# Experts' combination weights: made from spread slot and probability rows in place of transposes

## The diff under test

The combination matrix is made in its transposed form. VectorE writes each token's slot number, less 0, 114 and 228, and its two probabilities side by side (`packed`, 128 tokens by 64 columns for eight batches). TensorE transposes that once an iteration, behind step 3, and ScalarE copies it to SBUF. One DMA writes the 64 rows of 128 values to DRAM, and a second reads them back to each of 114 partitions (`spread`, 64 x 128 values in each). From step 8 on, VectorE compares the slot rows with the partition's own number and multiplies by the probability row, one operation of 114 x 384 for each of a token's two choices, and GpSimd adds the two.

```diff
+        PARTS = 2 * NCH + 2
+        packed = core.sb("m_packed", [P, N, PARTS])
+        rows_of = core.sb("m_rows_of", [N * PARTS, P])
+        rows_at = nc.dram_tensor("m_rows_at", [N * PARTS, P], F32).ap()
+        spread = core.sb("m_spread", [CHUNK, N, PARTS, P])
...
         @block.sync
         def _(sp):
             with sp.Fori(1, core.loop_end, STEP) as i:
+                sp.wait_ge(sem["row"], i + STEP)
+                sp.dma_start(rows_at, rows_of[:]).then_inc(sem["rows_out"], 16)
+                sp.wait_ge(sem["rows_out"], i // (STEP // 16) + 16)
+                sp.dma_start(spread[:].rearrange("p b k t -> p (b k t)"),
+                             rows_at.rearrange("r t -> (r t)").unsqueeze(0).broadcast_to([CHUNK, N * PARTS * P])
+                             ).then_inc(sem["rows_in"], 16)
                 sp.wait_ge(sem["x_out"], i + STEP)
...
-                def turn_combine(n):
-                    pe.wait_ge(sem["comb"], i + BATCH * (n + 1))
-                    pe.wait_ge(sem["ct"], i + BATCH * n)
-                    for j in range(NCH):
-                        ins = pe.transpose(psum[0:CHUNK, 0, j * P:(j + 1) * P],
-                                           comb[:, n % 2, j * CHUNK:(j + 1) * CHUNK], core.ident)
-                    ins.then_inc(sem["ct_ps"], BATCH)
+                def turn_packed():
+                    pe.wait_ge(prob_chain.sem, i - 1 + STEP)
+                    pe.wait_ge(sem["row"], i)
+                    pe.transpose(psum[0:N * PARTS, 0, 0:P], packed[:].rearrange("p b k -> p (b k)"),
+                                 core.ident).then_inc(sem["row_ps"], STEP)
...
-                    if k % NF == NF - 1 and k < STEPS:
-                        turn_combine(k // NF)
+                    if k == 3:
+                        turn_packed()
...
-                def combine_copy(n):
-                    act.wait_ge(sem["ct_ps"], i + BATCH * (n + 1))
-                    act.copy(ct[:, n, :], psum[0:CHUNK, 0, 0:NCH * P]).then_inc(sem["ct"], BATCH)
+                def packed_copy():
+                    act.wait_ge(sem["row_ps"], i + STEP)
+                    act.copy(rows_of[:], psum[0:N * PARTS, 0, 0:P]).then_inc(sem["row"], STEP)
...
                     silu(k)
-                    if k % NF == 0 and k:
-                        combine_copy(k // NF - 1)
+                    if k == 3:
+                        packed_copy()
...
+            def combine(i):
+                for n in range(N):
+                    pool.wait_ge(sem["c2"], i + BATCH * (n + 1))
+                    pool.tensor_tensor(ct[:, n, :], ct[:, n, :], second[:], ALU.add).then_inc(sem["ct"], BATCH)
...
-                def combine(n):
-                    if n >= 2:
-                        dve.wait_ge(sem["ct_ps"], i + BATCH * (n - 1))
-                    c = comb[:, n % 2, 0:SLOTS]
-                    dve.tensor_scalar(c, core.slot, back[:, 0, n:n + 1], prob[:, 0, n:n + 1], ALU.is_equal, ALU.mult)
-                    dve.tensor_scalar(comb2[:], core.slot, back[:, 1, n:n + 1], prob[:, 1, n:n + 1], ALU.is_equal,
-                                      ALU.mult).then_inc(sem["c2"], BATCH)
-                    dve.wait_ge(sem["c2"], i + BATCH * (n + 1))
-                    dve.tensor_tensor(c, c, comb2[:], ALU.add).then_inc(sem["comb"], BATCH)
-                    dve.wait_ge(sem["comb"], i + BATCH * (n + 1))
+                def combine(n, part):
+                    chunks = lambda ap: ap.rearrange("p (j t) -> p j t", j=NCH)
+                    if n == 0 and part == 0:
+                        dve.wait_ge(sem["rows_in"], i // (STEP // 16) + 16)
+                    if part < 2:
+                        if part == 1 and n:
+                            dve.wait_ge(sem["ct"], i + BATCH * n)
+                        out = ct[:, n, :] if part == 0 else second[:]
+                        ins = dve.scalar_tensor_tensor(out=chunks(out), in0=spread[:, n, part * NCH:(part + 1) * NCH, :],
+                                                       scalar=number[0:CHUNK, 0:1],
+                                                       in1=bc(spread[:, n, 2 * NCH + part, :], 1, NCH),
+                                                       op0=ALU.is_equal, op1=ALU.mult)
+                        if part == 1:
+                            ins.then_inc(sem["c2"], BATCH)
...
                 for k in range(STEPS):
-                    if k == 1:
-                        combine(0)
-                    if k % NF == 0 and k:
-                        combine(k // NF)
+                    if k >= STEPS - 3 * N:
+                        combine((k - STEPS + 3 * N) // 3, (k - STEPS) % 3)
```

More of the change, by code:

```diff
@@ L2841, in moe @@
         sem = sems(core, "m", "xn xnT_ps xnT logit_ps logit top idx oh diff eexp prob count_ps used pos key "
-                              "disp xt_ps xt h_ps h g_ps z act o_ps oT comb ct_ps ct or_ps orow y_ps x_out c1 c2", "stored padded")
+                              "disp xt_ps xt h_ps h g_ps z act o_ps oT row_ps row ct or_ps orow y_ps x_out c1 c2", "stored padded rows_out rows_in number")
         ln = LayerNorm(core, "mln")
@@ L2855, in moe @@
         ex = core.sb("m_ex", [P, N])
-        prob = core.sb("m_prob", [P, 2, N])
+        PARTS = 2 * NCH + 2
+        packed = core.sb("m_packed", [P, N, PARTS])
+        backs = packed[:, :, 0:2 * NCH].rearrange("p b (k j) -> p k j b", j=NCH)
+        prob = packed[:, :, 2 * NCH:PARTS].rearrange("p b k -> p k b")
+        rows_of = core.sb("m_rows_of", [N * PARTS, P])
+        rows_at = nc.dram_tensor("m_rows_at", [N * PARTS, P], F32).ap()
+        spread = core.sb("m_spread", [CHUNK, N, PARTS, P])
+        number = core.sb("m_number", [P, 1])
         pos = core.sb("m_pos", [P, 2, N])
@@ L2859, in moe @@
         key = core.sb("m_key", [P, 2, N])
-        back = core.sb("m_back", [P, 2, N])
         disp = core.sb("m_disp", [P, 2, SLOTS])
-        comb = core.sb("m_comb", [P, 2, SLOTS + PAD])
-        comb2 = core.sb("m_comb2", [P, SLOTS])
+        second = core.sb("m_second", [CHUNK, NCH * P])
         xt = core.sb("m_xt", [P, E, N, K])
@@ L3066, in iteration @@
                     slots_copy(i + STEP, 0)
-                combine_copy(N - 1)
                 def rows_copy(n):
@@ L3093, in _ @@
         def _(pool):
-            pool.memset(comb[:, :, SLOTS:], 0.0)
             pool.memset(o_all[:, N * SLOTS:], 0.0).then_inc(sem["padded"], 1)
-            with pool.Fori(1, core.loop_end, STEP) as i:
+            def combine(i):
+                for n in range(N):
+                    pool.wait_ge(sem["c2"], i + BATCH * (n + 1))
+                    pool.tensor_tensor(ct[:, n, :], ct[:, n, :], second[:], ALU.add).then_inc(sem["ct"], BATCH)
+            for s in range(STREAMS):
+                ln.rsqrt(pool, 1, s)
+            with pool.Fori(1, core.loop_end - STEP, STEP) as i:
                 for s in range(STREAMS):
-                    ln.rsqrt(pool, i, s)
+                    ln.rsqrt(pool, i + STEP, s)
+                combine(i)
+            combine(core.loop_end - 1)
         @block.vector
@@ L3154, in keys @@
                 link(dve.tensor_tensor(key[:], key[:], over[:], ALU.add))
-                ins = dve.scalar_tensor_tensor(out=back[:], in0=pos[:], scalar=float(K - 1), in1=idxf[:], op0=ALU.min, op1=ALU.add)
+                link(dve.scalar_tensor_tensor(out=backs[:, :, 0, :], in0=pos[:], scalar=float(K - 1), in1=idxf[:], op0=ALU.min,
+                                              op1=ALU.add))
+                for j in range(1, NCH):
+                    ins = dve.tensor_scalar(backs[:, :, j, :], backs[:, :, 0, :], float(-j * CHUNK), None, ALU.add)
                 chain.last(dve, ins)
@@ L3212, in iteration @@
                     dve.tensor_tensor(x, x, psum[:, 1, :], ALU.add).then_inc(sem["x_out"], UNIT)
+            dve.tensor_tensor(z[:, 0, 0:P], core.ident, core.slot[:, 0:P], ALU.mult).then_inc(sem["number"], 1)
+            dve.wait_ge(sem["number"], 1)
+            dve.tensor_reduce(number[:], z[:, 0, 0:P], AX_X, ALU.add).then_inc(sem["number"], 1)
             for s in range(STREAMS):
```

## The program it belongs to

```python
top_k_logits, expert_indices = jax.lax.top_k(logits, K)        # K = 2
expert_probs = jax.nn.softmax(top_k_logits, axis=-1)
...
h = jnp.einsum('eti,eih->eth', einp2, w_c_fc) + b_c_fc
g = jnp.einsum('eti,eih->eth', einp2, w_gate) + b_gate
o = jnp.einsum('eth,eho->eto', jax.nn.silu(h * g), w_c_proj) + b_c_proj
...
def collect(eo, i, p, pr):
    sel = eo[i, p]                                   # place p of expert i
    return jnp.sum(pr[..., None] * sel, axis=1)
```

## Where the time went without the edit

| | |
|---|---|
| median of three runs | 2290.37 us (2282.25 to 2297.09) |
| profiled execution | 2291.06 us, span 2289.0 us |
| span: TensorE / VectorE / ScalarE / GpSimd busy | 79% / 75% / 64% / 53% |
| from 1938 to 1995 us, in the experts: TensorE / VectorE / ScalarE / GpSimd | 56.08 / 34.92 / 37.19 / 2.56 us of 57 |
| the same stretch: granted clock, DMA | 1.00, 9 GB/s |
| three compare, multiply and add groups of `m_comb`, 64 each | 27.4, 27.6 and 30.4 us |
| transposes of `m_comb` | 192, 31.4 us busy |
| copies to `m_ct` | 64, 30.1 us |

### One profiled run, no edit

How to read it: one execution, slowest core, us unless ns; L and a number is a source line. 1 busy time by engine, 2 the same in 40 slices (tenths; PEclk the granted TensorE clock), 3 DMA queues, 4 the chain that set the end, 5 groups by cost and what they waited for, 6 DMA issues and landing times. The chain is left out here.

```text
span 2289.0 us, 51098 instructions
## 1 busy us (share of the span) xinstructions
PE 1809.8 (79%) x16165; PEld 1325.4 (58%) x16174; DVE 1725.6 (75%) x4051; ACT 1455.0 (64%) x2603; POOL 1212.8 (53%) x1170
## 2 busy tenths in 40 slices
PE   2777777699999953454478689999958999999998
PEld 2555555366666641222245467777745777777776
DVE  4899997488898859999868568888846665666653
ACT  1788888477777744555445368777725666666665
POOL 2556566388888866888767458888840000000000
PEclk7799999699999985555589789999979999999999
DMA  5000000111101021000000000000000000000000
GB/s 144 1 1 0 0 0 2 31 24 25 30 22 29 19 78 34 0 0 0 1 1 0 12 7 9 8 6 6 1 1 1 10 9 9 0 9 9 9 9 10
DMA packets 63115, 32.46 MB, mean 14 GB/s; under 512 B 27736, under 2 KB 59568, under 8 KB 63024
## 3 DMA queue, kind: packets, MB, share of 16 engines
q1 hardware_dynamic: 60576, 30.42, 5.0%
q10 hardware_dynamic: 2448, 0.90, 0.2%
HBM read 27.12 MB, written 4.19 MB: 14 GB/s over the span
## 5 line engine op out<-in xcount | busy, mean ns | idle before, releaser
L3189 DVE SCALAR_TENSOR_TENSOR m_z<-psum,bias_col,m_hb 128x304 f32<-128x304 f32 x256 | 135.1, 532 | 145.1 <-ACT m_hb L3034 136.8
L182 POOL TENSOR_SCALAR mln_ve<-mln_mv 128x4 f32<-128x4 f32 x16 | 3.8, 238 | 432.2 <-DVE mln_mv L160 432.2
L3034 ACT ACTIVATE m_hb<-psum,bias_col 128x304 f32<-128x304 f32 x256 | 131.3, 513 | 140.3 <-PE psum L2930 137.7
L2933 PE MATMUL psum<-m_xt,w_gate 128*128 128x304 f32 x512 | 174.3, 422 | 7.6 <-DVE m_z L3189 7.2
L1412 POOL TENSOR_TENSOR x_gated<-x_score,x_gate 128x1232 f32<-128x1232 f32 x64 | 168.6, 2635 | 12.5 <-ACT x_score L1347 9.5
L2930 PE MATMUL psum<-m_xt,w_fc 128*128 128x304 f32 x512 | 174.2, 422 | 0.6 <-ACT m_xt L3026 0.6
L2942 PE MATMUL psum<-m_hid,w_proj 128*128 128x304 f32 x512 | 170.2, 419 | 0.0
L470 POOL TENSOR_SCALAR_AFFINE_SELECT a_prob<-a_prob 128x1024 f32<-128x1024 f32 x128 | 137.8, 1100 | 51.2 <-ACT a_prob L515 50.5
L1354 ACT COPY x_pT<-psum 77x512 f32<-77x512 f32 x256 | 136.0, 582 | 44.7 <-PE psum L1225 43.2
L1419 POOL TENSOR_TENSOR x_gated<-x_gated,x_rden 128x1232 f32<-128x1232 f32 x64 | 143.9, 2249 | 35.7 <-DVE x_rden L1498 30.6
L509 ACT ACTIVATE a_prob<-psum 128x1024 f32<-128x1024 f32 x128 | 129.7, 1031 | 51.0 <-PE psum L619 30.4
(11 more groups left out here) (405 smaller groups left out, 5525.2 us busy)
## 6 DMA issues: line engine op xcount, KB each, us to landing
x_ctx<-in_ctx_dram SPq DMA_DIRECT2D x32, 154.0 KB
x_mask<-in_mask_BxSxS_ik_dram SPq DMA_DIRECT2D x64, 77.0 KB, 2.6
x_resident<-in_x_dram SPq DMA_DIRECT2D x8, 512.0 KB, 7.5
out_dram<-x_resident SPq DMA_DIRECT2D x8, 512.0 KB, 3.2
x_gate<-in_fside_BxSxS_dram SPq DMA_DIRECT2D x16, 154.0 KB, 2.5
w_fc<-in_L_ffn_w_c_fc_dram SPq DMA_DIRECT2D x1, 2048.0 KB, 9.1
w_gate<-in_L_ffn_w_gate_dram SPq DMA_DIRECT2D x1, 2048.0 KB, 14.2
const<-in_const_dram SPq DMA_DIRECT2D x1, 607.0 KB, 6.1
```

The source lines that it names most:

```text
L2933: pe.matmul(psum[:, 4 + k % 2, 0:N * K], core.w_gate[:, e, f * P:(f + 1) * P], rhs, start=True, stop=True).then_inc(sem["g_ps"], PER_STEP)
L3034: act.activation(hb[:, k % 2, :], psum[:, 2 + k % 2, 0:N * K], ACT.Identity, bias=bias[:, fcb + k:fcb + k + 1]).then_inc(sem["h"], PER_STEP)
L3189: dve.scalar_tensor_tensor(out=z[:, k % 2, :], in0=psum[:, 4 + k % 2, 0:N * K], scalar=bias[:, gb + k:gb + k + 1], in1=hb[:, k % 2, :], op ...
```

## A guess before measuring

TensorE was taken to bound the experts' steps. Per iteration, 8.5 us lost to the wait plus 2 for the clock less 3 gained made 7.5 us, 60 us for eight: 2350 us predicted, range 2315 to 2390 us.

## Measured

The edit cost 7.0% of the run time.

| | before | after |
|---|---|---|
| median | 2290.93 us (2282.25 to 2297.09, 4 runs) | 2452.03 us (2445.62 to 2456.89, 4 runs) |
| ratio to before | | 1.0701, 95% interval 1.0677 to 1.0725 |
| span of the profiled execution | 2289.0 us | 2455.1 us |

The kernel became 161 us slower. These are the waits of TensorE and of VectorE in the experts after the change: engine, who waited for whom, us in total, times, longest.

A forecast was written before the change was run, and what follows sets the result against it.

The forecast's parts named there:

- What bounds the stage, and where the new wait falls: Experts' 32 steps: TensorE sets the pace; spread rows start behind ScalarE's fourth SiLU, VectorE waits ahead of step 8's product.
- The transfer's duration: Spread read back to 114 partitions: 3.74 MB at 376 GB/s, 9.9 us and some 2 us latency, landing near 1963.5.
- a faster transfer: Spread lands before step 8, rows ready earlier and broadcast much faster: 2266 us; chance of faster by over 1% 0.05.
- The wait: Ahead of step 8's product in each iteration: VectorE held some 9.5 us, TensorE, a step ahead, loses about 8.5 us.
- The clock: TensorE's clock falls in the wait and rises after some 4 us of work: about 2 us an iteration.
- The gain: Experts without the weight transposes: 2.6 us and some 0.5 us of waits, less 0.15; about 3 us an iteration, 24 over eight.

## Review

### Why the prediction was wrong in size and right in direction

The main cause of the 161 us: the DMA that spreads the slot and probability rows to 114 partitions ran on six of the sixteen DMA engines, took 25.2 us for 3.74 MB, and VectorE waited 22.7 us for it in each of eight iterations, ahead of its product of step 8. TensorE lost 20.3 us of each. This is shown: with the rows sent to 128 partitions, 12% more bytes, the transfer took 12.1 us and the kernel 2350.0 us; with the first compare moved eight steps later as well, so that nothing waited for the rows, it took 2272.5 us, 20 us less than the kernel before the change.

- **What bounds the stage, and where the new wait falls: right.** The prediction said that TensorE sets the pace, that the rows go out behind ScalarE's fourth SiLU and that VectorE is held ahead of its product of step 8. The trace shows all three: ScalarE copies the rows at 1924.44 us, next after the fourth SiLU, which starts at 1924.07, and VectorE then stands 22.69 us ahead of that product.
- **The transfer's duration: the step that failed.** The prediction said: with every DMA engine busy this kernel moved 376 GB/s, so 3.74 MB take 9.9 us and some 2 us of latency. The rate was taken from a weight load to 128 partitions, in a window where the engines' share was 1.03, and carried over to 114 partitions. There the share was 0.375 and the rate 148 GB/s. The term measured 25.2 us and not 11.9. The prediction named a faster transfer as its rival and no slower one.
- **Why six engines.** With the rows sent to 114, 116 and 128 partitions, 6, 4 and 16 packets were in flight in the traces. The Trainium skill, DMA: Bandwidth & Descriptors, section Why a DMA increments its semaphore by 16 and not by 1, states a rule: a DMA runs on the largest number of engines, up to 16, that divides the slowest dimension of both sides. For 114 = 2 x 3 x 19 that is 6, for 116 = 4 x 29 it is 4, for 128 it is 16. The traces agree in all three counts. At four engines the time was longer than the count alone makes it: 47.2 us, where 29 packets of 1.21 us and the 2.2 us that the six-engine transfer took beside its packets would be 37.3. Why is open.
- **The wait: about right for the transfer that was assumed.** The prediction had VectorE held 9.5 us, TensorE losing 8.5, and a kernel of 2350 us. With the rows sent to 128 partitions, on sixteen engines, VectorE was held 9.5 us and the kernel took 2350.0 us. That the two agree to the microsecond is luck. The prediction's own times, 1963.5 less 1954.5, give 9.0 us; the write to DRAM took 1.8 us and not 2.5, TensorE lost 7.1 us and not 8.5, and the gain was smaller than reckoned.
- **The clock: about right.** The prediction put 2 us an iteration down to the fall of TensorE's clock in the wait, and had it rise again after some 4 us of work. After the wait TensorE worked at a granted clock of 0.5, which is 1.2 GHz, from 1952.84 to about 1955.7. That costs half of 2.9 us, 1.4 us. Between the changed kernel and the one in which nothing waited for the rows lie 179.5 / 8 = 22.4 us an iteration; the wait is 20.3 of them, and 2.1 us are left for the clock and for the engines to get back into step.
- **The gain: somewhat too large.** The prediction reckoned 24 us, 3 us an iteration, for the transposes taken away and the waits of TensorE that went with them. The kernel without the wait for the rows was 20.1 us faster than the one before, but in the traces only 17.3 us of it lie in the experts, 2.2 an iteration. The 0.32 us for three transposes stands (1.86 us between two steps before, 1.54 after). TensorE's wait in the fourth step of each iteration, 0.9 us in the mean, is gone, and it was longer than the 0.5 us reckoned: from the first to the last of its 32 steps an iteration became 3.4 us shorter. What the prediction had no term for is the end of an iteration, which became 1.5 us longer in all but the last. There VectorE's last product stands behind the new packing and a compare, and TensorE waits 0.8 us for the SiLU of that product, where it waited for none before.

### What to carry to other kernels

A bandwidth read from one transfer holds for another only if both use as many DMA engines. So look at the engines' share beside the GB/s (1.03 at 376 GB/s in the load that the rate came from, 0.375 at 148 GB/s here), and at the number of partitions: 128, 116 and 114 partitions took 12.1, 47.2 and 25.2 us for nearly the same bytes. It can pay to send rows that nobody reads. And when a detour through DRAM takes work off the bounding engine, price the steps between issue and first use: here, with the rows sent to 128 partitions, moving the first use from step 8 to step 16 turned a loss of 57 us into a gain of 20.

### What was not expected of the hardware

In the kernel with 128 partitions and the compares from step 16 on, a compare from SBUF is slower beside GpSimd's addition, and VectorE's product, one of whose inputs is in PSUM, is not. From its timeline:

```profile
1957.87 0.61 DVE L3197 SCALAR_TENSOR_TENSOR m_second<-m_spread,m_number 114x384 f32<-114x384 f32 x1
1958.62 1.00 POOL L3107 TENSOR_TENSOR m_ct<-m_ct,m_second 114x384 f32<-114x384 f32 x1 [17.29 <-DVE m_second L3197]
1958.86 0.53 DVE L3211 SCALAR_TENSOR_TENSOR m_z<-psum,bias_col,m_hb 128x304 f32<-128x304 f32 x1 [0.39 <-ACT m_hb L3043]
...
1971.83 1.00 POOL L3107 TENSOR_TENSOR m_ct<-m_ct,m_second 114x384 f32<-114x384 f32 x1 [4.37 <-DVE m_second L3197]
1972.05 1.20 DVE L3197 SCALAR_TENSOR_TENSOR m_ct<-m_spread,m_number 114x384 f32<-114x384 f32 x1
```

The compare that started 0.22 us into an addition took 1.20 us in place of 0.61. Of this kernel's 64 compares for a token's first choice, 42 started within an addition: they took 1.19 to 1.20 us when 0.78 us of it were left, 0.72 to 0.73 when 0.31 were left, and 0.63 to 0.64 when 0.22 were left. The other 22 took 0.61 to 0.62 us. In the kernel as changed, where compares and additions did not meet, all 64 of them took 0.607 to 0.620 us. The 64 products beside an addition took 0.52 to 0.54 us, like the others. The Trainium skill, SBUF — State Buffer, section Who interferes with whom, says that a VectorE instruction with two inputs in SBUF contends with a GpSimd instruction that reads SBUF, and one with at most one such input, outside the modes that use both ports, does not. The trace agrees in both. It cost nothing here that shows in TensorE's waits.
